# Macaron block: the order of work in the prologue of FF 1, and the place of the global net in FF 2

## What was changed

In FF 1, slice 1's first layer runs ahead of the first net, and the LayerNorm's statistics, normalisations and column sums of the later tiles move ahead on all engines; six tiles are turned by TensorE where it was four, and all but one of these use one area of PSUM, each waiting for the eviction of the one before. The loads of tiles 4 and 5 move ahead of layer 2's weights, and the global net's weights ahead of tiles 8 to 11. The global net runs before net (2,0). In FF 2 the global net runs before net (1,0), and part of slice 1's first layer moves behind net (0,0). A load of FF 2 waits for more stores.

```diff
--- before.py
+++ after.py
@@ -116,22 +116,24 @@
 
 def tensor_order(f):
     if f == "f1":
-        yield from [("tp", 0), ("tp", 1), *uv(0, 0, 1, 2, 3, 4, 5, 6, 7), ("tp", 2), ("tp", 3)]
-        yield from net(0, 0, (uv(1, 0), uv(1, 1), uv(1, 2)))
-        yield from [*uv(1, 3, 4, 5), *(("gs", t) for t in range(4)), *uv(1, 6, 7)]
-        yield from net(1, 0, (uv(2, 0), uv(2, 1), uv(2, 2)))
-        yield from [*uv(2, 3, 4, 5), *(("gs", t) for t in range(4, 8)), *uv(2, 6, 7)]
-        yield from net(2, 0, ([("gs", 8), ("gs", 9)], [("gs", 10), ("gs", 11)], [("gs", t) for t in range(12, 16)]))
-        yield from [("gc",), *uv(3, 0, 1, 2, 3)]
+        yield from [("tp", 0), ("tp", 1), *uv(0, 0, 1, 2, 3, 4, 5, 6, 7), ("tp", 2), ("gs", 0), ("gs", 1), ("gs", 2),
+                    ("tp", 3), *uv(1, 0, 1, 2, 3), ("gs", 3), ("tp", 4), *uv(1, 4, 5), ("gs", 4), ("tp", 5),
+                    *uv(1, 6, 7), ("gs", 5)]
+        yield from net(0, 0, (uv(2, 0), uv(2, 1), [("gs", 6), ("gs", 7), *uv(2, 2)]))
+        yield from [*uv(2, 3, 4), ("gs", 8), ("gs", 9), *uv(2, 5)]
+        yield from net(1, 0, (uv(2, 6), uv(2, 7), [("gs", 10), ("gs", 11)]))
+        yield from [*(("gs", t) for t in range(12, 16)), ("gc",)]
+        yield from net(2, 0, (uv(3, 0), uv(3, 1), uv(3, 2, 3)))
         yield from net(0, 1, (uv(3, 4), uv(3, 5), []))
         yield from net(1, 1, (uv(3, 6), uv(3, 7), []))
         yield from net(0, 2)
     else:
         yield from [*uv(0, 0, 1, 2, 3), ("gs", 11), ("proj", 24), ("proj", 25), *uv(0, 4), ("proj", 26), ("proj", 27),
                     ("gs", 12), *uv(0, 5), ("proj", 28), ("proj", 29), ("gs", 13), *uv(0, 6), ("proj", 30),
-                    ("proj", 31), ("gs", 14), *uv(0, 7), *uv(1, 0, 1), ("gs", 15), *uv(1, 2, 3)]
-        yield from net(0, 0, (uv(1, 4), uv(1, 5), uv(1, 6, 7)))
-        yield from [*net(1, 0, (uv(2, 0), uv(2, 1), uv(2, 2))), ("gc",)]
+                    ("proj", 31), ("gs", 14), *uv(0, 7), *uv(1, 0, 1), ("gs", 15)]
+        yield from net(0, 0, (uv(1, 2), uv(1, 3), uv(1, 4)))
+        yield from [("gc",), *uv(1, 5, 6, 7)]
+        yield from net(1, 0, (uv(2, 0), uv(2, 1), uv(2, 2)))
         yield from net(0, 1, (uv(2, 3), uv(2, 4), uv(2, 5, 6, 7)))
         yield from tensor_turn(f, 3)
     for t in range(4, NSL + 3):
@@ -167,24 +169,22 @@
 def scalar_order(f):
     if f == "f1":
         yield from [("ap", 0), ("xe", 0), ("ap", 1), ("xe", 1), ("g", 0, 0, 0), ("g", 0, 0, 1), ("v", 0, 0), ("ap", 2),
-                    ("ap", 3), ("v", 0, 1), ("xe", 2), ("xe", 3)]
-        yield from net(0, 0)
-        yield from [("g", 1, 0, 0), ("ap", 4), ("ap", 5), ("g", 1, 0, 1), ("v", 1, 0), ("ap", 6), ("ap", 7), ("v", 1, 1)]
-        yield from net(1, 0)
-        yield from [("ap", 8), ("g", 2, 0, 0), ("ap", 9), ("g", 2, 0, 1), ("ap", 10), ("v", 2, 0), ("ap", 11),
-                    ("v", 2, 1)]
-        yield from [("ap", 12), ("ap", 13), *net(2, 0), ("ap", 14), ("ap", 15), ("gc",), ("g", 0, 1, 0), ("g", 0, 1, 1)]
-        yield from net(0, 1)
-        yield from [("g", 1, 1, 0), ("g", 1, 1, 1), ("g", 3, 0, 0), ("v", 3, 0)]
-        yield from net(1, 1)
-        yield from [("g", 3, 0, 1), ("v", 3, 1), ("g", 0, 2, 0), ("g", 0, 2, 1)]
+                    ("ap", 3), ("v", 0, 1), ("xe", 2), ("xe", 3), ("ap", 4), ("ap", 5), ("g", 1, 0, 0), ("xe", 4),
+                    ("g", 1, 0, 1), ("xe", 5), ("ap", 6), ("v", 1, 0), ("ap", 7), ("v", 1, 1), ("ap", 8)]
+        yield from net(0, 0, ([("ap", 9)], [("ap", 10)], [("g", 2, 0, 0)]))
+        yield from [("ap", 11), ("g", 2, 0, 1), ("v", 2, 0), ("ap", 12), ("ap", 13)]
+        yield from net(1, 0, ([("v", 2, 1)], [("ap", 14)], [("ap", 15)]))
+        yield "gc",
+        yield from net(2, 0, ([("g", 0, 1, 0)], [("g", 0, 1, 1)], [("g", 1, 1, 0), ("g", 1, 1, 1), ("g", 3, 0, 0)]))
+        yield from net(0, 1, ([("v", 3, 0)], [], [("g", 3, 0, 1)]))
+        yield from net(1, 1, ([("v", 3, 1)], [], [("g", 0, 2, 0), ("g", 0, 2, 1)]))
+        yield from [("g", 2, 1, 0), ("g", 2, 1, 1)]
         yield from net(0, 2)
-        yield from [("g", 2, 1, 0), ("g", 2, 1, 1)]
     else:
         yield from [("g", 0, 0, 0), ("g", 0, 0, 1), ("v", 0, 0), ("v", 0, 1)]
         yield from net(0, 0)
-        yield from [("g", 1, 0, 0), ("g", 1, 0, 1), ("v", 1, 0), ("v", 1, 1)]
-        yield from [*net(1, 0), ("gc",), ("g", 0, 1, 0), ("g", 0, 1, 1), ("g", 2, 0, 0)]
+        yield from [("g", 1, 0, 0), ("gc",), ("g", 1, 0, 1), ("v", 1, 0), ("g", 0, 1, 0), ("g", 0, 1, 1), ("v", 1, 1)]
+        yield from [*net(1, 0), ("g", 2, 0, 0)]
         yield from [*net(0, 1), ("g", 1, 1, 0), ("g", 1, 1, 1), ("g", 2, 0, 1), ("v", 2, 0), ("v", 2, 1)]
         yield from scalar_turn(f, 3)
     for t in range(4, NSL + 4):
@@ -214,14 +214,14 @@
 
 def vector_order(f):
     if f == "f1":
-        yield from [("st", 0), ("st", 1), ("rs", 0), ("neg", 0), ("neg", 1), ("u", 0, 0), ("st", 2), ("u", 0, 1), ("st", 3),
-                    ("rs", 1), ("st", 4), ("u", 1, 0), ("st", 5), ("rs", 2), ("u", 1, 1), ("st", 6), ("st", 7), ("rs", 3),
-                    ("st", 8), ("u", 2, 0), ("st", 9), ("rs", 4), ("u", 2, 1), ("st", 10), ("st", 11), ("rs", 5),
-                    ("st", 12), ("st", 13), ("rs", 6), ("st", 14), ("st", 15), ("rs", 7), ("gc",), ("z", 0, 1),
-                    ("u", 3, 0), ("z", 1, 1), ("u", 3, 1), ("z", 0, 2), ("z", 2, 1), ("z", 1, 2)]
+        yield from [("st", 0), ("st", 1), ("rs", 0), ("neg", 0), ("neg", 1), ("u", 0, 0), ("u", 0, 1), ("st", 2),
+                    ("st", 3), ("rs", 1), ("st", 4), ("st", 5), ("rs", 2), ("u", 1, 0), ("u", 1, 1), ("st", 6),
+                    ("st", 7), ("rs", 3), ("st", 8), ("st", 9), ("rs", 4), ("u", 2, 0), ("st", 10), ("st", 11),
+                    ("rs", 5), ("u", 2, 1), ("st", 12), ("st", 13), ("rs", 6), ("st", 14), ("st", 15), ("rs", 7),
+                    ("gc",), ("z", 0, 1), ("u", 3, 0), ("z", 1, 1), ("u", 3, 1), ("z", 0, 2), ("z", 2, 1), ("z", 1, 2)]
     else:
         yield from [("u", 0, 0), ("u", 0, 1), *(("proj", gi) for gi in range(24, 32)),
-                    ("u", 1, 0), ("u", 1, 1), ("gs", 11), ("gc",), ("z", 0, 1), ("u", 2, 0),
+                    ("u", 1, 0), ("gs", 11), ("u", 1, 1), ("gc",), ("z", 0, 1), ("u", 2, 0),
                     ("z", 1, 1), ("u", 2, 1), ("z", 0, 2)]
         yield from vector_turn(f, 3)
     for t in range(4, NSL + 4):
@@ -243,11 +243,10 @@
 
 def sync_order(f):
     if f == "f1":
-        yield from [("h", 0, 0, 0), ("h", 0, 0, 1), ("h", 1, 0, 0),
-                    ("xt", 4), ("xt", 5), ("h", 1, 0, 1), ("xt", 6), ("xt", 7), ("xt", 8), ("h", 2, 0, 0), ("xt", 9),
-                    ("h", 2, 0, 1), *(("xt", t) for t in range(10, 16)), ("h", 0, 1, 0), ("h", 0, 1, 1), ("h", 1, 1, 0),
-                    ("h", 1, 1, 1), ("h", 3, 0, 0), ("h", 3, 0, 1), ("h", 0, 2, 0), ("h", 0, 2, 1), ("h", 2, 1, 0),
-                    ("h", 2, 1, 1)]
+        yield from [("h", 0, 0, 0), ("h", 0, 0, 1), ("h", 1, 0, 0), ("h", 1, 0, 1), ("xt", 6), ("xt", 7), ("xt", 8),
+                    ("h", 2, 0, 0), ("xt", 9), ("h", 2, 0, 1), *(("xt", t) for t in range(10, 16)), ("h", 0, 1, 0),
+                    ("h", 0, 1, 1), ("h", 1, 1, 0), ("h", 1, 1, 1), ("h", 3, 0, 0), ("h", 3, 0, 1), ("h", 0, 2, 0),
+                    ("h", 0, 2, 1), ("h", 2, 1, 0), ("h", 2, 1, 1)]
     else:
         yield from [("x2", 12), ("x2", 13), ("h", 0, 0, 0), ("h", 0, 0, 1), ("x2", 14), ("x2", 15),
                     ("h", 1, 0, 0), ("h", 1, 0, 1)]
@@ -455,7 +454,7 @@
         return buf[:, t:t + 1]
 
     LNO = {"f1": 1, "n2": 2, "f2": 3}
-    NTP = 4
+    NTP = 6
 
     def wait_xt(eng, t, stage):
 
@@ -474,7 +473,7 @@
     L3B, STB = 3072, 3584
     GCB = STB + 128
     L4B = L3B
-    TPB = (2048, 3072)
+    TPB = (2048, 1024)
 
     def v_weights(f, kc, h):
 
@@ -491,9 +490,9 @@
                 if t == 0:
                     pe.wait_ge(sem("ident"), 1)
                 if t >= 2:
-                    pe.wait_ge(sem("xe"), t - 1)
+                    pe.wait_ge(sem("xe"), t)
                 for c in range(CH):
-                    o = TPB[t % 2] + c * TL
+                    o = TPB[t == 1] + c * TL
                     mm = pe.matmul(PS[0:128, o:o + TL], xnp[t % NXP][:, c * 128:(c + 1) * 128], ident[:],
                                    start=True, stop=True)
                 mm.then_inc(sem("tp"), 1)
@@ -627,7 +626,7 @@
             elif what == "xe":
                 t, = of
                 act.wait_ge(sem("tp"), t + 1)
-                act.activation(xt_tile(t), PS[0:128, TPB[t % 2]:TPB[t % 2] + D].rearrange("p (c t) -> p c t", c=CH), AF.Copy
+                act.activation(xt_tile(t), PS[0:128, TPB[t == 1]:TPB[t == 1] + D].rearrange("p (c t) -> p c t", c=CH), AF.Copy
                                ).then_inc(sem("xe"), 1)
             elif what == "n2ap":
                 t, = of
@@ -927,7 +926,7 @@
             if t == 0:
                 pool.wait_ge(sem("f2g_pe"), 3)
```

(14 more changed lines are left out.)

## What the kernel has to compute

```python
x = x + 0.5 * ffn(layernorm(x))
x = x + attention(layernorm(x))
x = x + 0.5 * ffn(layernorm(x))

def ffn(x):
    gf = global_net(x.mean(axis=1))          # 1024 -> 512 -> 256 -> 1, gelu, sigmoid
    out = x
    for _ in range(3):
        tf = coupling_net(out)               # 1024 -> 1024 -> 512 -> 256 -> 1, gelu, sigmoid
        coupling = 0.1 + r * (0.7 * gf + 0.3 * tf - 0.5) * 2
        out = out + coupling * twist(out)    # twist permutes and negates quarters of the columns
    return out
```

## Baseline

| | |
|---|---|
| time, median of 3 runs | 1463.83 us |
| the profiled execution | 1467.24 us |
| its span, slowest core | 1465.5 us |
| spans of the 8 cores | 1449.0 to 1465.5 us |
| mean granted TensorE clock | 0.940 to 0.949 of full |
| TensorE busy (matmul) | 1231.7 us, 84% |
| ScalarE busy | 888.2 us, 61% |
| VectorE busy | 785.6 us, 54% |
| TensorE busy, 0 to 260 us | 171.6 us |

### One profiled run, no edit

The page is one execution under the profiler, slowest core; times in us unless marked ns, Lnnn a source line. Parts: engine busy times, 40 slices in busy tenths (PEclk is TensorE's granted clock), DMA queues, the critical chain, the costliest instruction groups (busy, mean ns, idle before and its releaser), DMA issues.

```text
span 1465.5 us, 23161 instructions; the slowest of 8 cores (1449.0 to 1465.5 us)
## 1 busy us (share of the span) xinstructions
PE 1231.7 (84%) x7814; PEld 566.1 (39%) x7814; DVE 785.6 (54%) x1499; ACT 888.2 (61%) x1143; POOL 76.7 (5%) x108
## 2 busy tenths in 40 slices
PE   4557579989968999988899999999999886999962
PEld 2234356655423333322223323333323343566651
DVE  4136378865523211155556666666666742576774
ACT  2234346655233222599999999999999222555541
POOL 2010001010110000000000000000000000011010
PEclk9787899989989999999999999999999997999996
DMA  9686236884672000300001132113111553357643
GB/s 184 153 102 144 44 71 123 157 162 79 131 158 58 1 1 1 144 1 1 1 30 36 37 65 67 43 37 65 37 37 37 96 120 80 66 116 156 133 120 110
DMA packets 184593, 117.42 MB, mean 80 GB/s; under 512 B 150416, under 2 KB 164496, under 8 KB 183968
## 3 DMA queue, kind: packets, MB, share of 16 engines
q1 hardware_dynamic: 158352, 59.80, 20.7%
q0 software_dynamic: 26128, 56.15, 16.7%
HBM read 68.79 MB, written 25.17 MB: 64 GB/s over the span
## 4 chain that ended last, share of the span: by engine, by line
PE 51%; ACT 22%; DMA 9%; issue 8%; DVE 5%; DVEq 3%; SPq 2%; ACTq 0%; POOL 0%; POOLq 0%
ACT PT L1214 18%; PE PS L556 11%; PE PS L536 10%; PE PS L971 7%; DMA f1hT<-f1hb 4%; PE PS L1162 4%; PE PS L985 4%; PE PS L1121 3%; PE PS L1181 3%; PE PS L569 3%; DMA f2hT<-f2hb 2%; PE PS L1189 2%; PE PS L975 1%; SPq L910 1%; PE PS L999 1%
## 5 line engine op out<-in xcount | busy, mean ns | idle before, releaser
L1214 ACT ACTIVATE PT<-PS,biasP 128x1024 bf16<-128x1024 f32 x512 | 521.0, 1166 | 15.8 <-PE PS L1162 15.8
L1162 PE MATMUL PS<-Q,K 64*128 64x512 bf16 x1024 | 200.9, 382 | 44.6 <-ACT PT L1214 40.7
L1181 PE MATMUL PS<-PT,vals 128*64 128x512 bf16 x1024 | 208.5, 404 | 0.4 <-ACT PT L1214 0.4
L556 PE MATMUL PS<-f1hT,wcn 128*128 128x256 bf16 x768 | 103.1, 300 | 67.5 <-DMA f1hT<-f1hb 67.4
L1162 PEld LDWEIGHTS PS<-Q,K 64*128 64x128 bf16 x1024 | 57.7, 92 | 177.6 <-issue 177.3
L556 PE MATMUL PS<-f2hT,wcn 128*128 128x256 bf16 x768 | 98.8, 293 | 27.0 <-DMA f2hT<-f2hb 26.6
L556 PEld LDWEIGHTS PS<-f1hT,wcn 128*128 128x128 bf16 x768 | 81.4, 107 | 88.5 <-issue 70.7
L1225 DVE RECIPROCAL rec<-rec 64x512 f32<-64x512 f32 x32 | 107.0, 3345 | 2.9
L1189 PE MATMUL PS<-PT,ones_c 128*32 128x512 bf16 x1024 | 102.5, 390 | 0.0
L1181 PEld LDWEIGHTS PS<-PT,vals 128*64 128x64 bf16 x1024 | 56.1, 106 | 116.9 <-issue 116.9
L556 PEld LDWEIGHTS PS<-f2hT,wcn 128*128 128x128 bf16 x768 | 79.7, 105 | 44.9 <-issue 28.4
(11 more groups left out here) (194 smaller groups left out, 1442.7 us busy)
## 6 DMA issues: line engine op xcount, KB each, us to landing
f1xl<-xs POOLq DMA_DIRECT2D x22, 512.0 KB, 6.9
x1d<-f1xl POOLq DMA_DIRECT2D x16, 512.0 KB, 7.1
xr<-x1d SPq DMA_DIRECT2D x16, 512.0 KB, 3.5
x2d<-xr SPq DMA_DIRECT2D x16, 512.0 KB, 3.1
f2xl<-x2d POOLq DMA_DIRECT2D x16, 512.0 KB, 4.8
y<-f2xl POOLq DMA_DIRECT2D x16, 512.0 KB, 3.2
wpf<-Wpj SPq DMA_DIRECT2D x4, 1024.0 KB, 9.6
f1wcn<-cw POOLq DMA_DIRECT2D x2, 1024.0 KB, 18.4
```

Of the source, the lines that this page charges most:

```text
L556: mm = pe.matmul(PS[0:128, o:o + SL], wcn2[:, kc * 512 + m * 128:kc * 512 + (m + 1) * 128], hT[f][k % 4][:, kc * SL:(kc + 1) * SL], start= ...
L1162: mm = pe.matmul(PS[0:128, s0 + 512 * h:s0 + 512 * h + QBL], KB[kt // 4][64 * h:64 * h + 64, ko:ko + 128], QB[qb][64 * h:64 * h + 64, p * ...
L1181: pe.matmul(PS[64 * h:64 * h + 64, o:o + QBL], vals[:, v:v + 64], PT[(g - 2) % 4][:, h * QBL:(h + 1) * QBL], start=(kt == 0), stop=(kt == ...
L1214: act.activation(PT[g % 4][:], PS[0:128, s0:s0 + 1024], AF.Exp, bias=biasP[:, p:p + 1], scale=0.125).then_inc(sem("t_exp"), 1)
```

## Forecast, written ahead of the run

The prediction took TensorE to be short of data, with the LayerNorm holding back the global net and net (0,1). Gains of 32 + 6 + 10 less 5 us for new waits, 43 us, gave 1421 us, range 1403 to 1441 us.

## On the chip

The edit saved 2.9% of the run time.

The changed kernel takes 1421.59 us, median of four executions, beside 1463.83 us for the kernel before, median of three: a ratio of 0.9713, 95% interval 0.9684 to 0.9743. In its profiled execution the cores' spans are 1404.7 to 1418.6 us (median 1413.4 us on one die and 1412.1 us on the other; before 1456.7 and 1455.9 us), the mean granted TensorE clock is 0.957 to 0.965, and TensorE is busy for 204.3 us of the first 260 us where it was 171.6 us.

A forecast was written before the change was run, and what follows sets the result against it.

The forecast's parts named there:

- TensorE waits for data, and slice 1's first layer fills the first wait: FF 1, before the first net's layer 2: 64 matmuls, about 17 us, go into TensorE's idle 16.98 us.
- The second transpose starts some 25 us earlier and has landed when its net comes: FF 1, second net's hidden activations: transposing DMA starts some 25 us earlier, so TensorE's 15.22 us wait should go.
- The LayerNorm holds back; its last pair of tiles ends near 91 us and net (0,1) starts near 113 us; 32 us are gained: FF 1: global net needs all eight tile pairs, 6.3 us each on VectorE; net (0,1) started at 145.2 us before.
- 5 us of new waits inside nets: FF 1: ScalarE waits for later pairs between its evictions, so TensorE idles inside nets; 5 us lost.
- 6 us from the gelus of net (1,1) ahead of net (0,1): FF 1: TensorE's 6.13 us wait before net (1,1) should go, its gelus now running before net (0,1).
- 10 us from FF 2's global net: FF 2: global net ahead of net 1 should remove most of the 12.99 us before net (0,1); counted 10 us.
- All of it is on the path; attention only shifts: Whole kernel: all the counted gains shorten the path, and attention behind them only shifts.
- The strongest way to the other side: FF 1: ScalarE's evictions of nets 0 and 1 behind late normalisations stall each net 15 to 20 us; kernel 1468 us.

## Looking back

### Why the prediction was right

The time was forecast at 1421 us and came out at 1421.6 us. The mechanism was right in the main, but the hit to within a microsecond is luck: three terms were too large, by some 6 us together, and a gain of 8.1 us that the forecast had not seen made up for it. (Below, a net (s, c) is layers 2 to 4 of slice s in cycle c, and a turn is the transposing DMA that makes its input.)

The main cause of the outcome is that slice 1's activations are made and turned ahead of the first net: the last turn of net (1,0)'s input goes out at 54.5 us instead of 78.0 us (slowest cores), and TensorE has other work while it lands. In the kernel before, net (1,0) waited a median of 12.4 us, after a wait of 16.9 us before net (0,0). With slice 1's first layer, its gelus and its turns moved ahead, and nothing else, net (1,0) started 22.2 us and net (0,1) 22.3 us earlier, of the 24.0 us that the whole change gives at net (0,1), and the kernel took 1446.5 us, a ratio of 0.9906. With TensorE's part of that move alone, net (0,1) gained 2.2 us and the kernel nothing (ratio 0.9999).

- *TensorE waits for data, and slice 1's first layer fills the first wait.* Right, and shown: 16.98 us of idle time became none. But it was half of the reason: with TensorE's list alone changed, the empty time moved to net (1,0), from 12.4 to 22.9 us. The turns do not share the queues with the loads, as the forecast has it: they have a queue of their own and share the 16 DMA engines (between 30 and 60 us the loads' queue took 92.9% of these engines' time and the turns' queue 11.7%).
- *The second transpose starts some 25 us earlier and has landed when its net comes.* Right, if narrowly: it starts 23.5 us earlier, takes 24.6 us to land where it took 15.5 us (slowest cores), and the wait before net (1,0) has a median of 0.3 us, with 2.6 to 4.0 us left on three cores. This needs ScalarE's list, where the gelus of net (1,0) now precede the first net's evictions.
- *The LayerNorm holds back; its last pair of tiles ends near 91 us and net (0,1) starts near 113 us; 32 us are gained.* The last pair ended at 91.58 us on the slowest core, but not for the reasons given: seven pairs of 6.3 us and six bias additions of 1.2 us on 33 us make 84.5 us, and VectorE also waited 12.3 us for TensorE's first layers of slices 1 and 2. What failed is the step from there to net (0,1), which started at 117.61 us on that core. VectorE, done with the last pair, waited 7.93 us more for TensorE's sums of the tiles, since TensorE had stood idle for 4.91 and 2.00 us inside net (1,0), the first behind ScalarE's normalisations of the pair before. The gain at this point was a median of 24.0 us, not 32 us; 2.9 of the missing 8 us are the baseline, for 145.2 us was the start on the slowest core, and the median core started at 142.3 us.
- *How much of this is the LayerNorm's.* With the first layer, gelus and turns moved alone, the last pair ended 10.0 us later than in the changed kernel (102.5 against 92.5 us, medians of the cores), the global net came 6.3 us later and net (0,1) only 1.7 us, since the changed kernel does net (2,0) between these two. The LayerNorm's steps moved alone gave 12.1 us at net (0,1), by sending the last loads out at 47 to 55 us, so that net (1,0)'s turns landed in 3.3 and 3.1 us (slowest core). The two do not add up: each alone shortens the wait before net (1,0), from 12.4 us to 3.6 us and to 2.6 us.
- *5 us of new waits inside nets.* They came, between ScalarE's normalisations and evictions, and they were larger on the slowest core: 2.81, 4.91 and 2.00 us, 9.7 us in all. In 32 less 5 us, 27 us, against 24.0 us measured, the term is off by 3 us.
- *6 us from the gelus of net (1,1) ahead of net (0,1).* The size was about right, 6.0 us between net (0,1) and net (2,1) by the medians and 5.0 us by the means, but it came by another way. The wait before net (1,1) fell from 6.1 to 0.1 us, but only 2.2 us of that had been gained when net (1,1) started: inside net (0,1) TensorE now waits 1.31 and 2.22 us for ScalarE's evictions (slowest core), where it waited for none before. 3.5 us more came by net (0,2), whose wait fell from 8.7 to 6.3 us. With the first layer, gelus and turns of slice 1 alone the wait before net (1,1) stayed at 6.2 us; the order of these gelus was not tried by itself.
- *Not forecast: 8.1 us between nets (2,1) and (1,2).* ScalarE now runs the two gelus of net (2,1) ahead of net (0,2). They free the z tiles (buffers that VectorE fills with the next first layers); put back behind net (0,2), VectorE waited 12.83 us for the tile, its bias addition for slice 4 was late, ScalarE's evictions of net (2,1) stood behind the gelu that needed it, and the kernel took 1430.6 us, with net (1,2) 8.0 us later.
- *10 us from FF 2's global net.* The mechanism was right and the size nearly: from the last score matmul to the last matmul a core took a median of 306.6 us before, 298.0 us after and 306.7 us with FF 2 put back, 8.6 us. By the ratios it is 6.3 us, uncertain by some 6 us (with FF 2 put back the kernel took 1426.8 us). The wait of 13.1 us before net (0,1) went, but part of it came back at net (1,0), whose wait was 7.07 us on the slowest core (median 3.2 us, before 2.6 us).
- *All of it is on the path; attention only shifts.* Right: by the means of the cores 35.7 us were there when net (1,2) started, and 35.3 us at the last score matmul.

Summed by stages (means of the cores), 22.7 + 5.0 + 8.1 - 0.4 + 8.9 us are some 44 us, where the forecast had 32 + 6 + 10 - 5 us, 43 us. The measured times differ by 42.2 us; each is that of its slowest core.

The strongest way to the other side was that evictions behind late normalisations would stall each net by 15 to 20 us. The stall is real, but the largest on any core was 5.67 us, since the loads of the later tiles came in time: VectorE's longest wait for one was 1.26 us.

### What to carry to other kernels

When an engine waits for data that others make, filling its idle time with later work only moves the wait, unless the work that makes the next data moves too: follow the input of the next wait back through every engine's list and the DMA queue. Where two changes shorten the same wait, each alone shows much of the gain and the sum overstates it (22.3 and 12.1 us here, against 24.0 us for the whole change). Look also for short operations that free a buffer another engine needs; two gelus of 1 us, one net too late in ScalarE's list, cost 8 us.

### What the runs showed of the hardware

A transposing DMA suffers far more from loads in flight than its size suggests. One turn of a 128 x 1024 bf16 tile took 3.0 us at best and 23.3 us at worst from issue to landing in the first 240 us of the kernel before (slowest core, median 3.2 us). Between 30 and 60 us the two queues there carried this (queue and kind, packets, MB, share of the 16 engines' time):

```profile
q0 software_dynamic: 3244, 6.27, 92.9%
q1 hardware_dynamic: 2112, 0.52, 11.7%
```

The loads (software queue) and the two turns issued in that stretch (hardware queue) have packets of the same order in number, but the turns move a twelfth of the bytes, and their median to landing in this stretch was 20.1 us, where two loads of 512 KB, twice the size, took 14.1 us. The Trainium skill, page "DMA: Bandwidth & Descriptors", section "Queues, rings and completion order", says that each DMA engine goes round the queues that have work, a packet at a time. The counts do not contradict that, but no run here varied the size or the number of packets, so it is not shown. What the runs show is the price: with the loads out of the way net (1,0)'s turns landed in 3.1 and 3.3 us, and in the changed kernel, beside loads, the last of them took 18.0 to 29.4 us on the eight cores.

An empty wait cost twice here. Behind 16.98 us of idle time the 32 layer 2 matmuls took 6.45 us, at a granted clock of 0.56 while they ran, near the lower level of 1.2 GHz; the same matmuls without a wait took 3.65 us, at 1.00, the full 2.4 GHz.
